# Adding late expert results into two planes, summing the other two planes behind the tiles, and shorter VectorE steps

## The chip, the cores and the metric

The kernel runs on one core of one Trainium2 chip. A core has five engines with one instruction queue each: TensorE (PE, matrix products; its weight loads are PEld), VectorE (DVE), ScalarE (ACT), GpSimd (POOL) and SyncE (SP, which here only issues transfers), and 16 DMA engines that move data between the chip's main memory and the on-chip SBUF. The metric is the device time of one execution, in microseconds (us).

## The reference, cut to what matters

64 sequences pass three stages. What counts for this change is which rows go where at the end:

```python
h = _L0_tok_ref(x, ...)                       # 5-tap convolution, relu, batch norm: (64, 121, 128)
h = h + attention(layernorm(h))               # 8 heads of 16, softmax over 121 positions
# mixture of experts over the 64*121 = 7744 tokens
tw = _routing_weights(layernorm(h), ...)      # (7744, 16): up to 2 of 4 groups x up to 2 of 4 experts
for e in range(16):
    out = out + tw[:, e:e+1] * ((silu(xf @ W1[e]) * (xf @ W3[e])) @ W2[e])   # hidden width 512
return h + out
```

A token has at most four experts with a weight above zero. The kernel computes only those.

## The kernel before, in words

**Attention and routing.** One loop of steps `n` goes over the 64 sequences; each step works on several sequences at different stages (scores of `n`, the transposed probabilities of `n-1`, the output product of `n-3`, the second layer norm of `n-7`, the router's product of `n-8`). VectorE, in `step` (from L1124): reads the router's logits of sequence `n-9` from PSUM (L1144), computes two small vectors from mean and `rstd` (`shift1`, L1185, and `rstd1`, L1187), and normalizes with `tensor_scalar` for the first norm (`xn`, L1190) and the second (`xn2`, L1195). GpSimd computes `rstd` for two steps at a time (L741, L743). Eight sequences are a routing group. VectorE spreads the routing of a group over five of the next eight steps (`route_part`). Then GpSimd scatters the group's token rows into `routed` in memory, one indirect transfer for each sequence and pick, 32 for a group and 256 in all (L770), four of them per step; a small instruction, `group_marker` (L759), stands ahead of each group.

**Experts.** The rows in `routed` are sorted by expert and worked off in tiles of 512 rows. Here they are 37. The expert stage starts when six of the eight groups are scattered. For a tile, TensorE computes four chunks `c` of the hidden layer: gate into `scores_ps`, up into `pt_ps`, both with two buffers, and a down product that lags by two chunks, each product as three matmuls of split operands (L920 to L922). ScalarE applies silu (L1086) and rounds the hidden chunk (L1067); VectorE multiplies gate and up (L1488, `hid`), computes the low half (L1453, `hid_lo`), the row weights (L1460 to L1468), and scales the finished rows (L1477). The gate product of chunk `c` waits for `hid` of chunk `c-2`.

**Planes.** The four picks of a token are written to four planes of `planes`, each 7744 x 128. The row number travels with the token: token + pick x 7744. GpSimd writes a tile's results with four indirect transfers of 128 rows (L788, in `add_rows`), two tiles behind. No row is written twice, so no transfer waits for another. Planes 1 to 3 are filled with zeros in the attention stage (L563), since not every token has four picks; plane 0 always has one.

**Order of the tiles.** `tiles` (L435) is called by each engine: 12 early tiles, four more that are sure to exist (`SURE_TILES` is 16), then rounds of four tiles under a condition, in a hardware loop, then `rest` single tiles, then `finish`. With 37 tiles the rounds cover tiles 16 to 35 and tile 36 is a rest.

**End.** When all rows have landed, SyncE loads the planes in four parts, one per quarter of the tokens, four planes each: 16 transfers of 968 KB into eight buffers (L629). VectorE adds each to the residual stream (L1520), and SyncE stores each finished part (L623).

## Time and profile before

| | us |
|---|---|
| median of 3 runs | 940.53 (939.9 to 941.44) |
| the profiled execution, its own time | 940.12 |
| its span, first to last instruction | 938.3 |
| PE busy | 733.1 |
| DVE busy | 743.4 |
| ACT busy | 584.4 |
| POOL busy | 540.2 |

The busy times overlap. The stages follow each other: convolution until about 62 us, attention and routing until about 504 us, the experts until about 887 us, the summing of the planes until the end. Each stage has its own limit, so the shares over the whole span say little.

### The profile page before, as it was taken

How to read it: one execution, taken by the hardware profiler on the slowest of the kernel's cores; microseconds unless marked ns; L12 is line 12 of the kernel's file. 1: busy time of each engine (PE TensorE's matmuls, PEld its weight loads, DVE VectorE, ACT ScalarE, POOL GpSimd, SP SyncE). 2: the span in 40 equal slices, each digit the busy share in tenths (PEclk: the TensorE clock that was granted, in tenths of full speed). 3: DMA queues.
4: the chain of work that ended last, by engine and by line, in shares of the span. 5: the costliest groups of instructions: out<-in, count | busy, mean ns of one | idle time of the engine just before them, and what ended most of it. 6: DMA issues, size and time to landing. Idle time of an engine off the chain costs nothing.

```text
span 938.3 us, 17531 instructions
## 1 busy us (share of the span) xinstructions
PE 733.1 (78%) x4700; PEld 548.7 (58%) x4700; DVE 743.4 (79%) x2151; ACT 584.4 (62%) x1500; POOL 540.2 (58%) x609
## 2 busy tenths in 40 slices
PE   6957888878786878787631799999999999998200
PEld 2315666656665666565521678888788888876200
DVE  0458998999999999999783688888788888886295
ACT  1437999979797989798511356666666666664100
POOL 2057655127777767787777777887445454544400
PEclk9978999999899999999855899999999999999655
DMA  8888764448332323232346997768766766663299
GB/s 217 345 328 316 261 208 185 171 148 282 102 89 63 84 56 87 61 99 65 82 113 235 372 325 253 281 231 355 298 249 213 256 217 247 231 232 107 87 424 366
DMA packets 59448, 195.67 MB, mean 209 GB/s; under 512 B 13236, under 2 KB 30189, under 8 KB 52333
## 3 DMA queue, kind: packets, MB, share of 16 engines
q1 hardware_dynamic: 42268, 164.34, 48.9%
q0 software_dynamic: 17104, 30.44, 10.6%
q8 instruction: 34, 0.56, 0.2%
q14 instruction: 42, 0.34, 0.1%
HBM read 109.73 MB, written 80.98 MB: 203 GB/s over the span
## 4 chain that ended last, share of the span: by engine, by line
PE 40%; POOL 17%; DVE 14%; issue 10%; DMA 8%; ACT 6%; SPq 3%; DVEq 0%; POOLq 0%; ACTq 0%
POOL routed L770 14%; DMA resid<-planes 4%; PE scores_ps L920 3%; PE scores_ps L921 3%; PE scores_ps L922 3%; PE pt_ps L921 3%; PE pt_ps L922 3%; PE pt_ps L920 3%; DVE row_low L1177 3%; PE proj_ps L813 2%; ACT probs L1021 2%; PE dve_ps L813 2%; PE act_ps L934 2%; PE dve_ps L950 2%; PE o_ps L922 2%
## 5 line engine op out<-in xcount | busy, mean ns | idle before, releaser
L770 POOL DMA_INDIRECT routed<-rows_all,slots x256 | 265.2, 1036 | 81.8 <-issue 81.8
L788 POOL DMA_INDIRECT planes<-resid,out_ids x148 | 155.2, 1049 | 39.5 <-issue 35.1
L1067 ACT ACTIVATE hid_hi<-resid 128x512 fp32r<-128x512 f32 x148 | 93.7, 633 | 109.1 <-DVE resid L1488 109.1
L1021 ACT ACTIVATE probs<-scores_ps,row_low 121x121 f32<-121x121 f32 x512 | 137.5, 408 | 2.1 <-DVE row_low L1177 1.8
L1488 DVE TENSOR_TENSOR resid<-resid,pt_ps 128x512 f32<-128x512 f32 x148 | 101.7, 687 | 42.0 <-PE pt_ps L922 32.8
L1453 DVE TENSOR_TENSOR hid_lo<-resid,hid_hi 128x512 fp32r<-128x512 f32 x148 | 102.7, 694 | 20.6 <-ACT hid_hi L1067 17.0
L1086 ACT ACTIVATE resid<-scores_ps 128x512 f32<-128x512 f32 x148 | 88.5, 598 | 36.7 <-PE scores_ps L922 35.0
L1050 ACT ACTIVATE v_heads<-act_ps,bv_heads,head_mask 128x121 f32<-128x121 f32 x256 | 101.4, 568 | 0.0
L841 PE MATMUL scores_ps<-v_heads,q_cm 64*121 64x484 f32 x256 | 70.1, 619 | 25.8 <-ACT probs L1021 24.4
L1177 DVE TENSOR_REDUCE row_low<-scores_ps 121x8 f32<-121x968 f32 x64 | 74.1, 1157 | 3.2 <-PE scores_ps L841 2.6
L866 PE MATMUL pt_ps<-ident,probs 121*121 121x121 f32 x512 | 75.0, 292 | 0.0
L1029 ACT ACTIVATE probs_t<-pt_ps 121x484 f32<-121x484 f32 x128 | 71.5, 660 | 1.5 <-PE pt_ps L866 1.5
L858 PE MATMUL o_ps<-probs_t,v_tok 121*32 121x121 f32 x1024 | 40.1, 273 | 41.1 <-DVE att L1170 41.1
L866 PEld LDWEIGHTS pt_ps<-ident,probs 121*121 121x121 f32 x512 | 62.7, 195 | 12.0 <-issue 12.0
L920 PE MATMUL scores_ps<-x_hi,w_slot 128*128 128x512 f32 x148 | 65.8, 445 | 4.6 <-issue 2.8
L754 POOL TENSOR_TENSOR marker<-eps_t 128x1 f32<-128x1 f32 x37 | 8.9, 240 | 93.6 <-DVE resid L1477 93.3
L921 PE MATMUL scores_ps<-x_lo,w_slot 128*128 128x512 f32 x148 | 59.5, 402 | 0.0
L922 PE MATMUL scores_ps<-x_hi,w_slot 128*128 128x512 f32 x148 | 59.2, 400 | 0.0
L921 PE MATMUL pt_ps<-x_lo,w_slot 128*128 128x512 f32 x148 | 59.0, 399 | 0.0
L922 PE MATMUL pt_ps<-x_hi,w_slot 128*128 128x512 f32 x148 | 58.8, 397 | 0.0
L920 PE MATMUL pt_ps<-x_hi,w_slot 128*128 128x512 f32 x148 | 58.5, 395 | 0.0
L858 PEld LDWEIGHTS o_ps<-probs_t,v_tok 121*32 121x32 f32 x1024 | 24.4, 109 | 51.9 <-issue 46.2
(220 smaller groups left out, 1904.9 us busy)
## 6 DMA issues: line engine op xcount, KB each, us to landing
w_slot<-halves_w SPq DMA_DIRECT2D x38, 1536.0 KB, 7.3
halves_w<-w_slot SPq DMA_DIRECT2D x14, 1536.0 KB, 6.0
rows_all<-routed SPq DMA_DIRECT2D x38, 328.0 KB, 7.0
planes<-zeros SPq DMA_DIRECT2D x12, 968.0 KB
w_raw<-expert_w SPq DMA_DIRECT2D x11, 768.0 KB, 8.4
conv_in<-planes SPq DMA_DIRECT2D x8, 968.0 KB, 13.8
resid<-planes SPq DMA_DIRECT2D x8, 968.0 KB, 19.1
routed<-pad_rows SPq DMA_DIRECT2D x16, 328.0 KB, 10.3
```

The costliest lines, as they stand in the source:

```text
L770: pool.indirect_dma_start(out=routed, out_offset=bass.IndirectOffsetOnAxis(ap=slots[:, g, i:i + 1], axis=0), in_=rows[:, g * R + i % R, :] ...
L788: pool.indirect_dma_start(out=planes, out_offset=bass.IndirectOffsetOnAxis(ap=out_ids[:, at, s:s + 1], axis=0), in_=y_rows[:, at, s, :], i ...
L866: mm = pe.transpose(pt_ps[0:SEQ, h // 4, (h % 4) * SEQ:(h % 4 + 1) * SEQ], probs[:, (u - 1) % 2, h, :], ident[0:SEQ, 0:SEQ])
L920: pe.matmul(ps, w_h, x_h, start=start, stop=False)
L921: pe.matmul(ps, w_h, x_l, start=False, stop=False)
L922: return pe.matmul(ps, w_l, x_h, start=False, stop=stop)
L1021: ex = nc.scalar.activation(probs[:, u % 2, h, :], scores_ps[0:SEQ, h // 4, (h % 4) * SEQ:(h % 4 + 1) * SEQ], ACT.Exp, bias=row_low[:, u % ...
L1050: cp = nc.scalar.activation(v_heads[:, u % 2, h, :], vT_ps, ACT.Identity, bias=bv_heads[:, h:h + 1], scale=head_mask[:, h:h + 1])
L1067: nc.scalar.activation(hid_hi[:, c, :], hid[:, c % 2, :], ACT.Copy).then_inc(hid_hi_done, 1)
L1177: nc.vector.tensor_reduce(row_low[:, p, :].rearrange("p (a h) -> p a h", a=2), scores_ps[0:SEQ, :, 0:4 * SEQ].rearrange("p a (h j) -> p a ...
L1453: nc.vector.tensor_tensor(hid_lo[:, c, :], hid[:, c % 2, :], hid_hi[:, c, :].bitcast(F32), ALU.subtract).then_inc(hid_ready, 1)
L1488: nc.vector.tensor_tensor(hid[:, c % 2, :], silu[:, c % 2, :], up_ps[c % 2], ALU.mult).then_inc(hid_done, 1)
```

## The change

Five edits:

1. Tiles 0 to 13 (`PLAIN_TILES` is 14) still write their rows to the plane of the pick. From tile 14 on, the row number is the token's own, plus 7744 for odd tiles, and the indirect transfer adds to what is in memory. Two tiles of one parity can hold the same token, so `add_rows` of tile `t` first waits until those of `t-2` have landed. All four planes are now filled with zeros (16 transfers, was 12).
2. Planes 2 and 3 are final once tiles 0 to 13 have landed. They are loaded and added in four portions, two parts each, behind the next four rounds of tiles (16 to 31), which now stand outside the hardware loop (`MID_ROUNDS`), for all engines.
3. At the end only planes 0 and 1 are loaded: eight transfers, eight additions, four stores.
4. VectorE reads the logits of four sequences with one instruction, and computes `shift1` and `rstd1` for two sequences at a time.
5. `xn` and `xn2` are computed by `scalar_tensor_tensor` with `rstd` as a broadcast tensor in place of `tensor_scalar` with two per-row scalars.

```diff
+MID_ROUNDS = 4
+LOOP_TILES = SURE_TILES + MID_ROUNDS * ROWS
+PLAIN_TILES = SURE_TILES - 2
+LOGIT_RING = 4
-ZEROED = (PICKED - 1) * PARTS
-SUM_RING = 8
+ZEROED = PICKED * PARTS
+ADDED_PLANES = 2
+SUM_RING = ADDED_PLANES * PARTS
+MID_RING = 2
+MID_SUMS = (PICKED - ADDED_PLANES) * PARTS
...
@@ tiles
+            if before_rounds is not None:
+                before_rounds()
+            for r in range(MID_ROUNDS):
+                with eng.If(SURE_TILES + r * ROWS < rounds_end):
+                    for u in range(ROWS):
+                        tile(SURE_TILES + r * ROWS + u, u)
+                if between is not None:
+                    between(r)
...
@@ sync
+            def load_mid(r):
+                if r == 0:
+                    plain_landed(sp)
+                for k in range(ADDED_PLANES, PICKED):
+                    i = r * (PICKED - ADDED_PLANES) + k - ADDED_PLANES
+                    if i >= MID_RING:
+                        sp.wait_ge(summed, i - MID_RING + 1)
+                    sp.dma_start(mid_part[i % MID_RING], plane_flat[k][:, r, :]).then_inc(plane_in[i % MID_RING], 16)
...
             for c in range(PARTS):
-                for k in range(PICKED):
-                    i = c * PICKED + k
-                    if i >= SUM_RING:
-                        sp.wait_ge(summed, i - SUM_RING + 1)
-                    sp.dma_start(plane_part[i % SUM_RING], plane_flat[k][:, c, :]).then_inc(plane_in[i % SUM_RING], 16)
+                for k in range(ADDED_PLANES):
+                    i = c * ADDED_PLANES + k
+                    sp.dma_start(plane_part[i], plane_flat[k][:, c, :]).then_inc(plane_in[i], 16)
...
@@ gpsimd
             def add_rows(t, u):
                 pool.wait_ge(y_rows_ready, t + 1)
+                if since(t, PLAIN_TILES + 2):
+                    pool.wait_ge(added[(u - 2) % ROWS], added_before(t - 2, u - 2) + 16 * SUB)
                 mark(t)
...
+                        pool.indirect_dma_start(out=planes, out_offset=to, in_=y_rows[:, at, s, :], in_offset=None,
+                                                compute_op=ALU.add).then_inc(landed, 16)
...
@@ tensor
-                    need(pe, logits_done, n - 9)
+                    if ok(n - 9) and (n - 9) % LOGIT_RING == LOGIT_RING - 1:
+                        pe.wait_ge(logits_done, (n - 9) // LOGIT_RING + 1)
...
@@ vector
-                if has3:
-                    nc.vector.tensor_tensor(logits[:, (u - 9) % R, :], logit_ps,
-                                            route_b, ALU.add).then_inc(logits_done, 1)
+                if has3 and (n - 9) % LOGIT_RING == LOGIT_RING - 1:
+                    first = (n - 9) % R - (LOGIT_RING - 1)
+                    nc.vector.tensor_tensor(logits[:, first:first + LOGIT_RING, :], logit_ps,
+                                            route_b.unsqueeze(1).broadcast_to([SEQ, LOGIT_RING, LOGITS]), ALU.add).then_inc(logits_done, 1)
...
-                    nc.vector.tensor_scalar(xn2[:, r2, :], resid[:, n - 7, :], mv[:, then, 1, 0:1], rstd[:, then, 1:2],
-                                            ALU.subtract, ALU.mult).then_inc(xn2_ready, 1)
+                    nc.vector.scalar_tensor_tensor(out=xn2[:, r2, :], in0=resid[:, n - 7, :], scalar=mv[:, then, 1, 0:1],
+                                                   in1=rstd[:, then, 1:2].broadcast_to([SEQ, D]),
+                                                   op0=ALU.subtract, op1=ALU.mult).then_inc(xn2_ready, 1)
...
+            def sum_mid(r):
+                if r == 0:
+                    dve.wait_ge(resid_in, 16)
+                for k in range(PICKED - ADDED_PLANES):
+                    i = r * (PICKED - ADDED_PLANES) + k
+                    sum_part(i, r, mid_part[i % MID_RING], plane_in[i % MID_RING], 16 * (i // MID_RING + 1))
+            tiles(dve, tile, finish, unrolled=True, between=sum_mid)
```

VectorE at the end of the round of tiles 16 to 19. Before, the last `hid_lo` of a tile is followed at once by the first `hid` of the next (here two tiles of the code that stands ahead of the loop; in the program's names `resid<-resid,pt_ps` is `hid`):

```order
L1453 TENSOR_TENSOR hid_lo<-resid,hid_hi 128x512
L1488 TENSOR_TENSOR resid<-resid,pt_ps 128x512
L1477 TENSOR_SCALAR resid<-dve_ps,w_row 128x128 x2
L1453 TENSOR_TENSOR hid_lo<-resid,hid_hi 128x512
L1488 TENSOR_TENSOR resid<-resid,pt_ps 128x512
L1477 TENSOR_SCALAR resid<-dve_ps,w_row 128x128 x2
L1453 TENSOR_TENSOR hid_lo<-resid,hid_hi 128x512
```

Of the changed kernel, the same place, with the line numbers of the changed file:

```order
L1538 TENSOR_TENSOR resid<-resid,pt_ps 128x512
L1527 TENSOR_SCALAR resid<-dve_ps,w_row 128x128 x2
L1500 TENSOR_TENSOR hid_lo<-resid,hid_hi 128x512
L473 UNCONDITIONAL_BRANCH
L1569 TENSOR_TENSOR rows_all<-rows_all,resid 128x1936 x2
L473 COMPARE_AND_BRANCH
L1538 TENSOR_TENSOR resid<-resid,pt_ps 128x512
L1527 TENSOR_SCALAR resid<-dve_ps,w_row 128x128 x2
L1500 TENSOR_TENSOR hid_lo<-resid,hid_hi 128x512
```

Two additions of 1936 columns now stand between the last `hid_lo` of a round and the first `hid` of the next tile, at four places.

SyncE at the end of the program, before:

```order
L629 DMA conv_in<-planes 128x1936 x4
L629 DMA resid<-planes 128x1936 x4
L629 DMA conv_in<-planes 128x1936 x4
L623 DMA out<-rows_all 128x1936
L629 DMA resid<-planes 128x1936 x4
L623 DMA out<-rows_all 128x1936 x3
```

And in the changed kernel:

```order
L663 DMA conv_in<-planes 128x1936 x4
L663 DMA resid<-planes 128x1936 x4
L659 DMA out<-rows_all 128x1936 x4
```

Eight loads and all waits for a free buffer among them are gone from the end.

## Rows read from the trace of the kernel before

**Rows 1.** Busy time by stretch: us, busy (instructions) of PE, PEld, DVE, ACT, POOL; clock, DMA share, GB/s
```profile
206.00:453.00 247.00, 199.34 (x1846) 151.84 (x1845) 230.25 (x905) 215.17 (x681) 191.45 (x206) 0.97 0.34 98
560.00:860.00 300.00, 297.24 (x1414) 239.38 (x1413) 250.31 (x517) 186.97 (x322) 173.03 (x191) 1.00 0.70 251
887.00:938.30 51.30, 0.00 (x0) 0.00 (x0) 34.80 (x16) 0.00 (x0) 0.00 (x0) 0.50 0.95 387
```

**Rows 2.** POOL's timeline, 205 to 454 us: start, length, instruction
```profile
205.98 0.19 POOL L759 TENSOR_TENSOR group_marker<-eps_t 128x1 f32<-128x1 f32 x1
255.71 0.18 POOL L759 TENSOR_TENSOR group_marker<-eps_t 128x1 f32<-128x1 f32 x1
...
405.19 0.18 POOL L759 TENSOR_TENSOR group_marker<-eps_t 128x1 f32<-128x1 f32 x1
...
453.25 0.18 POOL L759 TENSOR_TENSOR group_marker<-eps_t 128x1 f32<-128x1 f32 x1
```

**Rows 3.** VectorE's timeline in two attention steps, 270 to 280 us
```profile
270.74 1.16 DVE L1177 TENSOR_REDUCE row_low<-scores_ps 121x8 f32<-121x968 f32 x1
...
276.37 0.18 DVE L1144 TENSOR_TENSOR logits<-o_ps,rowp 121x20 f32<-121x20 f32 x1
276.47 0.28 DVE L1153 BATCH_NORM_STATS2 stat<-resid 121x6 f32<-121x128 f32 x1
...
277.34 1.15 DVE L1177 TENSOR_REDUCE row_low<-scores_ps 121x8 f32<-121x968 f32 x1
278.41 0.15 DVE L1185 SCALAR_TENSOR_TENSOR shift<-mv,rstd 121x1 f32<-121x1 f32 x1
...
278.54 0.40 DVE L1190 TENSOR_SCALAR xn<-dve_ps,mv,rstd 121x128 f32<-121x128 f32 x1
278.86 0.34 DVE L1195 TENSOR_SCALAR xn<-resid,mv,rstd 121x128 f32<-121x128 f32 x1
279.11 0.34 DVE L1201 SCALAR_TENSOR_TENSOR resid<-dve_ps,rstd,rowp 121x128 f32<-121x128 f32 x1
279.38 0.33 DVE L1207 SCALAR_TENSOR_TENSOR q_a<-proj_ps,colp,rope_sb 128x121 f32<-128x121 f32 x1
```

**Rows 4.** The expert stage around the end of a tile, 693 to 704 us
```profile
693.77 0.69 DVE L1488 TENSOR_TENSOR resid<-resid,pt_ps 128x512 f32<-128x512 f32 x1
694.11 0.60 PE L934 MATMUL act_ps<-ident,rows_all 128*128 128x128 f32 x4
...
696.63 0.39 PE L920 MATMUL scores_ps<-x_hi,w_slot 128*128 128x512 f32 x1
...
703.33 0.60 PE L934 MATMUL act_ps<-ident,rows_all 128*128 128x128 f32 x4
```

**Rows 5.** TensorE's timeline ahead of the last tile
```profile
861.40 0.47 PE L920 MATMUL scores_ps<-x_hi,w_slot 128*128 128x512 f32 x1 [2.85 <-issue]
```

**Rows 6.** PE alone in two stretches (columns as in rows 1), and a wait from 180 to 300 us
```profile
862.80:866.20 3.40, 3.40 (x11) 0.51 0.01 2
700.00:710.00 10.00, 10.00 (x50) 1.00 0.71 248
...
PE o_ps L858 <- DVE att L1170: 16.0, 13, 2.2
```

**Rows 7.** The end, 886 to 938 us: the loads on SP's queue, and VectorE
```profile
886.77 2.04 SPq L629 DMA_DIRECT2D conv_in<-planes  x4
...
891.48 4.46 DVE L1520 TENSOR_TENSOR rows_all<-rows_all,conv_in 128x1936 f32<-128x1936 f32 x2 [14.03 <-DMA conv_in<-planes]
...
908.55 2.18 DVE L1520 TENSOR_TENSOR rows_all<-rows_all,resid 128x1936 f32<-128x1936 f32 x1 [0.16 <-DMA resid<-planes]
...
928.48 4.50 DVE L1520 TENSOR_TENSOR rows_all<-rows_all,resid 128x1936 f32<-128x1936 f32 x2 [0.17 <-DMA resid<-planes]
```

**Rows 8.** Line L788: lengths in ns (min/median/max); from issue to landing
```profile
L788 POOL DMA_INDIRECT planes<-resid,out_ids x148: 954/959/1473, 588.2 to 883.8; - x148
...
DMA to landing us min/median/max: 2.2/6.3/11.2
```

More of the change, by code:

```diff
@@ L433, in rows_landed, with tiles @@
             return (b - u % 2) * 8 + 16
-        def tiles(eng, tile, finish, late=None, unrolled=False):
+        def tiles(eng, tile, finish, late=None, unrolled=False, before_rounds=None, between=None):
             for t in range(EARLY_TILES if unrolled else ROWS):
@@ L611, in late @@
                 sp.wait_ge(scattered[1], 16 * SCATTERS * (ROUTES - EARLY_GROUPS))
[L612 to L616 removed]
+            def load_mid(r):
[6 more added lines that the diff above has]
+                    sp.dma_start(mid_part[i % MID_RING], plane_flat[k][:, r, :]).then_inc(plane_in[i % MID_RING], 16)
+            rounds_end, rest = tiles(sp, load_tile, lambda t, u: load_tile(t, u % ROWS), late, unrolled=True, between=load_mid)
+            sp.wait_ge(summed, MID_SUMS)
+            sp.wait_ge(added_early, (EARLY_TILES - ROWS) * 16 * SUB)
+            for k in range(ROWS):
+                landed = (rounds_end - (EARLY_TILES - ROWS)) * (16 * SUB // ROWS)
                 if k < ROWS - 1:
@@ L799, in _ @@
             pool.wait_ge(table_ready, 1)
-            tiles(pool, tile, finish, unrolled=True)
+            tiles(pool, tile, finish, unrolled=True, before_rounds=lambda: plain_landed(pool))
         @block.tensor
@@ L1512, in finish, with sum_part @@
                 out_half(t - 1, u - 1, 1)
-            tiles(dve, tile, finish, unrolled=True)
-            dve.wait_ge(resid_in, 16)
-            for i in range(PARTS * PICKED):
-                here = resid_flat[:, i // PICKED, :]
-                dve.wait_ge(plane_in[i % SUM_RING], 16 * (i // SUM_RING + 1))
-                if i % PICKED:
-                    dve.wait_ge(summed, i)
-                nc.vector.tensor_tensor(here, here, plane_part[i % SUM_RING], ALU.add).then_inc(summed, 1)
+            def sum_part(i, c, part, landed, count):
+                here = resid_flat[:, c, :]
+                dve.wait_ge(landed, count)
+                if i:
+                    dve.wait_ge(summed, i)
+                nc.vector.tensor_tensor(here, here, part, ALU.add).then_inc(summed, 1)
+            def sum_mid(r):
[5 more added lines that the diff above has]
+            tiles(dve, tile, finish, unrolled=True, between=sum_mid)
+            for i in range(SUM_RING):
+                before = MID_SUMS // MID_RING if i < MID_RING else 0
+                sum_part(MID_SUMS + i, i // ADDED_PLANES, plane_part[i], plane_in[i], 16 * (before + 1))
 def lay_out(inputs):
```

80 lines of the change are left out of this document (47 added, 33 removed).

## The prediction

> **What bounds the kernel now.** I read the stages first, since no engine bounds the whole. The table of busy time by stretch [rows 1] is to be read for the column that is full. In the attention stage (206 to 453 us) VectorE is busy 230 of 247 us and GpSimd 191. GpSimd's 0.3 us between two scatters is also its own time, so it is fuller than it looks. In the expert stage (560 to 860 us) TensorE is busy 297 of 300 us at full clock and VectorE 250: TensorE is the bound, and VectorE has 50 us to spare over 32 tiles, some 1.5 us per tile. At the end (887 to 938.3) only transfers run, at 387 GB/s and 95% of the DMA engines, with 34.8 us of VectorE's additions beside them.
>
> Then GpSimd's timeline [rows 2], to see who paces the attention stage. The reader is to look at the distance of the group markers: 49.7 us for the first group, but 48.06 from 405.19 to 453.25, where nothing but scatters and GpSimd's own `rstd` stands between. 48.06 is the floor that GpSimd sets for a group of eight steps; what lies above it is VectorE's.
>
> **The end.** Before, the first load is issued at 886.77, the eighth addition (start 908.55, 2.18 long) ends at 910.73, and the sixteenth (928.48 + 4.50) at 932.98 [rows 7]. The span ends 5.3 us later, with the last store. The changed kernel loads and adds exactly the first eight, into the same eight buffers, and issues its last store after the eighth addition. So 932.98 - 910.73 = 22.3 us go. The eight loads may even land earlier, as eight others no longer queue behind them; I count nothing for it.
>
> Ahead of it SyncE waits for the last tile's rows. A plain transfer needs at least 2.2 us to land [rows 8]. The trace shows no adding one. It must read its target and write it: at best the same, at worst twice the median of 6.3, so between 0 and 6.3 us more; I take the 2.2 again, one more quiet trip. The end gives 22.3 - 2.2 = 20.1 us.
>
> **The sums behind the tiles.** What the end loses comes back in the expert stage: eight additions, in four blocks of two. Two in a row took 4.46 us [rows 7]. Each block stands on VectorE's queue between the last `hid_lo` of a round and the `hid` of the next tile's chunk 0. That `hid` starts at 693.77 in a steady tile, with no idle time ahead of it [rows 4]. Behind a block it starts at about 698.2 and ends at 698.9. The gate product of chunk 2 waits for it, since it writes the same PSUM buffer; it started at 696.63 [rows 4]. So TensorE stands 2.3 us, and VectorE's 1.5 us of slack per tile then take it back to its place: each later `hid` is ready before its gate product. Queued behind the blocked `hid` are also the scaled rows, for which TensorE's transpose waits more than 2 us later, so it comes free in time. Four blocks: 9.2 us.
>
> A stall has a second price. After TensorE had stood 2.85 us ahead of the last tile [rows 5], its clock was down, at 0.51, for 3.4 us [rows 6]: half speed, 1.7 us lost. Shorter waits do not always do it: in the attention stage TensorE waits 13 times up to 2.2 us for `att` [rows 6], and the clock of that stage is 0.97 over all. 2.3 us lies between. I take two drops of four, 3.4 us. The bounds: nothing at all if something lets TensorE run ahead, and 4 x (4.46 + 1.7) = 24.6 us if no slack counts and each block is followed by a drop. I take 9.2 + 3.4 = 12.6 us.
>
> What these blocks wait for is on time. SyncE issues the loads of a round behind those of its last tile, two tiles before VectorE comes to the addition, some 18 us; a load of this size in a queue of eight takes up to 14 us. They add 7.9 MB to about 150 us in which the DMA engines are 70% busy [rows 1], to about 85%. Behind them on SyncE's queue stand the weights of the next tile, three tiles ahead of need. Were this cover gone, TensorE would wait for weights as at a late load, some 5 us per round. The branches around the rounds replace the loop's.
>
> **The adding scatters.** GpSimd has 0.96 us per transfer and 0.3 between, with a marker 5.4 us per tile, of a tile's 9.22 us (703.33 - 694.11, [rows 4]). Where an adding transfer costs GpSimd no more, it is hidden. The wait for `t-2` looks at transfers issued two tiles before, 18 us; the longest landing was 11.2 [rows 8]. Behind that wait stand only later rows, with four buffers. What an adding transfer costs GpSimd no row shows: from 0 more up to the spare 3.8 us per tile it is free, and I take 0.
>
> **The attention stage.** The removed VectorE time, by distance from start to start [rows 3]: the logits take 0.10 us (276.37 to 276.47), gone in three of four steps, with 60 more columns in the fourth: 0.06 to 0.075, I take 0.06. `shift1` and `rstd1` take 0.13 (278.41 to 278.54), halved: 0.065. `xn` as `tensor_scalar` takes 0.32 (278.54 to 278.86); the nearest `scalar_tensor_tensor` on the same PSUM source, L1201, takes 0.27: 0.05. `xn2` takes 0.25 (278.86 to 279.11) and gains nothing. Together 0.175 us per step. It counts only where VectorE is full: long steps of 6.6 us (270.74 to 277.34) and more, with routing work, are five of eight; in the other three ScalarE or the products decide. From the first routing to the marker at 453.25 there are six such groups: 6 x 5 x 0.175 = 5.2 us. GpSimd's floor allows 453.25 - 205.98 - 5 x 48.06 = 7.0 us in five of them, so most of it can be taken. After 453 GpSimd's scatters alone decide and nothing is gained. Bounds: 2 us (only the excess of the first groups counts) to 8 us. I take 5.
>
> For `xn2` a rule of the Trainium skill speaks against the change ("VectorE: DVE Perf Modes", section "The perf-mode tier table (the rule you actually need)"): an fp32 `tensor_scalar` in SBUF runs two elements per cycle, a two-tensor operation one; from its 1227 and 2293 ns for 2048 columns, 128 columns would cost an estimated 67 ns more, and the gain of 5 us would be 3. The trace does not bear it out at this width: 0.34 us long and 0.25 us apart, as for the one-per-cycle forms beside it [rows 3].
>
> The four more zero transfers (3.9 MB) fall where the DMA engines are 34% busy [rows 1]: nothing.
>
> **Sum.** Against the profiled execution's own 940.12 us: -22.3 + 2.2 + 12.6 - 5 = -12.5, 927.6 us. The median of the runs is 0.4 higher, 940.53, so 928.0.
>
> **The rivals.**
> *The sums pass cheaply.* No clock drops, attention gains 8 us, landing unchanged: -22.3 + 9.2 - 8 = -21, 919. For it: the waits up to 2.2 us at nearly full clock. Against: the one stall above 2.3.
> *The leaner steps give nothing*, since GpSimd's scatters pace the attention stage whatever VectorE does: the change does not do what it says there. -12.5 + 5 gives 933. For it: 191 us plus gaps of 247. Against: markers up to 2 us above the floor.
> *A block costs TensorE its full length and a clock drop*: 24.6 us in place of 12.6, with 4.4 for the landing and 2 gained ahead: +4.7, 945, slower. It decides from 6.3 us per block, where the rest of the sum (-25.1) is used up. For it: no idle time ahead of `hid`. Against: 2.9 us between the old `hid` and the gate product.
> *The adding scatter is slow on GpSimd.* Place: 23 tiles from 14 on. It decides from (9.22 - 0.4) / 4 = 2.2 us per transfer with its gap, 1.26 now. At 2.5 a tile takes 10.4, 23 tiles are 27 us late, less nothing: 928 + 27 = 955, slower. For it, a sentence of the Trainium skill ("DMA: Bandwidth & Descriptors", "Rules for kernel authors"): the accumulate reads its destination and writes it later, so each row makes two trips; by that the landing, and not GpSimd's time, would grow. Against: GpSimd would have to work almost twice as long for the same 128 rows.
>
> **Numbers.** Forecast 0.45 (own range 922 to 933), cheap sums 0.2, nothing in the attention stage 0.17, full blocks 0.08, slow scatters 0.10. 918 to 938 leaves out the two slower ones and the edge of the cheap one, about 0.2. A difference under 0.2% (1.9 us) counts as none. Faster: the first three, 0.82, and the mild half of the full blocks, less what may hide: 0.83. Same 0.03. Slower 0.14.
>
> **What would show it.** In the changed profile: eight additions behind the last landing, the span ending some 29 us after the first load of planes; four gaps of about 2.3 us on TensorE, one tile pitch each in four, released by VectorE's `hid`, and a clock under 1.0 behind about half of them; transfers of `add_rows` still near 1.0 us; the marker of the sixth group 3 to 7 us earlier than 453; `xn2` at 0.34 us. Wrong would be: gaps of over 4 us, waits of GpSimd for `t-2`, a marker that does not move, or waits of VectorE for the loaded planes between the tiles.

## The result, and the profile after

The changed kernel takes 934.9 us (median of 10 runs, 933.76 to 939.05) against 941.0 us for the kernel before (10 runs beside them, 938.44 to 942.82). The ratio is 0.9946, with a 95% interval of 0.9929 to 0.9962: faster by 5.1 us, between 3.6 and 6.7. The forecast was 928.0, 12.5 us faster. The direction held, and the time lies inside the wide range of 918 to 938, but outside the forecast's own 922 to 933. The size did not hold: less than half of the gain came.

The profiled execution of the changed kernel took 934.74 us, with a span of 933.0 against 938.3. Its windows answer to [rows 1] (us, busy time and instructions of PE, PEld, DVE, ACT, POOL; granted clock, DMA share, GB/s):

```profile
206.00:453.00 247.00, 204.08 (x1863) 156.03 (x1862) 226.11 (x844) 215.75 (x683) 192.79 (x207) 0.95 0.39 116
560.00:860.00 300.00, 291.42 (x1353) 232.72 (x1352) 254.38 (x500) 178.75 (x309) 209.00 (x183) 0.98 0.84 270
901.30:933.00 31.70, 0.00 (x0) 0.00 (x0) 17.40 (x8) 0.00 (x0) 0.00 (x0) 0.50 0.94 375
710.00:720.00 10.00, 9.04 (x36) 7.10 (x37) 8.83 (x20) 6.03 (x11) 7.06 (x5) 0.83 1.00 371
```

The reader is to see three things. In 560 to 860 TensorE does fewer matmuls in the same 300 us (1353, it was 1414), so the expert stage has become longer. GpSimd is busy 209 us there, it was 173: its transfers have become dearer. And at the end the DMA share is 0.94 with only eight additions beside it: what is short there is the DMA engines, not VectorE.

The time is best followed from mark to mark. Where the stages begin and end, from the timelines of PE, DVE and SP of the changed kernel (start, length, instruction):

```profile
503.58 1.12 PE L976 MATMUL act_ps<-ident,rows_all 128*128 128x128 f32 x4 [22.70 <-DMA rows_all<-routed]
885.79 1.13 DVE L1527 TENSOR_SCALAR resid<-dve_ps,w_row 128x128 f32<-128x128 f32 x4 [1.88 <-PE dve_ps L992]
901.24 1.93 SPq L663 DMA_DIRECT2D conv_in<-planes  x4
923.13 2.18 DVE L1569 TENSOR_TENSOR rows_all<-rows_all,resid 128x1936 f32<-128x1936 f32 x1 [1.11 <-DMA resid<-planes]
```

The same first mark in the kernel before:

```profile
507.77 1.12 PE L934 MATMUL act_ps<-ident,rows_all 128*128 128x128 f32 x4 [20.40 <-DMA rows_all<-routed]
```

The last scaled rows of the kernel before end at 877.45:

```profile
876.32 1.13 DVE L1477 TENSOR_SCALAR resid<-dve_ps,w_row 128x128 f32<-128x128 f32 x4 [1.89 <-PE dve_ps L950]
```

That gives:

| stretch | before | after | difference | forecast |
|---|---|---|---|---|
| start to the first tile's transpose | 507.77 | 503.58 | -4.2 | -5 |
| first tile to the last scaled rows | 369.7 | 383.3 | +13.7 | +12.6 |
| last scaled rows to the first load of planes | 9.3 | 14.3 | +5.0 | +2.2 |
| first load of planes to the end | 51.5 | 31.8 | -19.8 | -22.3 |
| span | 938.3 | 933.0 | -5.3 | -12.5 |

These are differences between two single profiles. How steady the second row is can be seen from the other profiles of this case. Six kernels have the expert code of the kernel before, and their stage took 366.4 to 369.7 us; four have that of the changed kernel, and theirs took 383.3 to 384.3. The means, 367.9 and 383.8, lie 15.8 apart, so that the 13.7 is on the small side.

### The profile page after: what moved, and what is told of

Same layout as the page of the kernel before. It is cut to its first block, busy times and chain, and to the rows that moved or that the text cites. A ratio compares the mean times of both kernels' runs of the same rounds, so it can differ in the third digit from the quotient of the medians.

```text
span 933.0 us, 16993 instructions
## 1 busy us (share of the span) xinstructions
PE 742.5 (80%) x4700; PEld 555.6 (60%) x4700; DVE 731.8 (78%) x2039; ACT 585.1 (63%) x1500; POOL 595.7 (64%) x610
## 3 DMA queue, kind: packets, MB, share of 16 engines
q1 hardware_dynamic: 42844, 168.30, 50.1%
## 4 chain that ended last, share of the span: by engine, by line
PE 40%; DVE 21%; ACT 11%; POOL 10%; issue 10%; DMA 6%; SPq 1%; DVEq 1%; POOLq 0%; ACTq 0%
POOL routed L804 7%; ACT probs L1063 4%; DVE row_low L1220 3%; PE pt_ps L964 3%; PE pt_ps L963 3%; PE scores_ps L962 3%; PE scores_ps L964 3%; PE scores_ps L963 3%; PE pt_ps L962 3%; PE proj_ps L854 2%; ACT v_heads L1092 2%; PE dve_ps L854 2%; DMA resid<-planes 2%; PE dve_ps L992 2%; ACT probs_t L1071 2%
## 5 line engine op out<-in xcount | busy, mean ns | idle before, releaser
L830 POOL DMA_INDIRECT planes<-resid,out_ids x92 | 151.2, 1644 | 25.4 <-issue 22.8
L828 POOL DMA_INDIRECT planes<-resid,out_ids x56 | 57.1, 1019 | 15.0 <-issue 13.0
L964 PE MATMUL pt_ps<-x_hi,w_slot 128*128 128x512 f32 x148 | 60.2, 407 | 0.0
L962 PE MATMUL pt_ps<-x_hi,w_slot 128*128 128x512 f32 x148 | 59.5, 402 | 0.0
L890 PEld LDWEIGHTS proj_ps<-cm,attn_sb 128*128 128x128 f32 x128 | 19.8, 195 | 58.4 <-ACT cm L1084 50.1
```

What stands on the lines that cost most here:

```text
L830: pool.indirect_dma_start(out=planes, out_offset=to, in_=y_rows[:, at, s, :], in_offset=None, compute_op=ALU.add).then_inc(landed, 16)
L962: pe.matmul(ps, w_h, x_h, start=start, stop=False)
L964: return pe.matmul(ps, w_l, x_h, start=False, stop=stop)
```

## The experiments

### What a block of two additions costs, and what a single one does

In the changed kernel each block of two additions is followed by a gap on TensorE. These are VectorE's row of the first block, and TensorE's four gaps (the bracket is the idle time before the instruction and who ended it):

```profile
705.15 0.69 DVE L1500 TENSOR_TENSOR hid_lo<-resid,hid_hi 128x512 fp32r<-128x512 f32 x1 [0.18 <-ACT hid_hi L1109]
705.76 4.45 DVE L1569 TENSOR_TENSOR rows_all<-rows_all,resid 128x1936 f32<-128x1936 f32 x2
710.13 0.68 DVE L1538 TENSOR_TENSOR resid<-resid,pt_ps 128x512 f32<-128x512 f32 x1
...
710.96 0.47 PE L962 MATMUL scores_ps<-x_hi,w_slot 128*128 128x512 f32 x1 [1.97 <-DVE resid L1538]
...
711.90 0.63 PE L962 MATMUL pt_ps<-x_hi,w_slot 128*128 128x512 f32 x1
...
751.67 0.47 PE L962 MATMUL scores_ps<-x_hi,w_slot 128*128 128x512 f32 x1 [1.97 <-DVE resid L1538]
...
792.52 0.47 PE L962 MATMUL scores_ps<-x_hi,w_slot 128*128 128x512 f32 x1 [1.97 <-DVE resid L1538]
...
833.67 0.47 PE L962 MATMUL scores_ps<-x_hi,w_slot 128*128 128x512 f32 x1 [1.97 <-DVE resid L1538]
```

The gap is where the prediction put it, and 1.97 us where it said 2.3. But the first is followed by matmuls of 0.63 us in place of 0.39: the clock is down. The windows of 10 us behind the other three blocks say the same as that of 710 to 720:

```profile
750.00:760.00 10.00, 8.29 (x31) 6.33 (x32) 8.69 (x18) 5.66 (x10) 6.80 (x5) 0.83 0.93 345
790.00:800.00 10.00, 7.91 (x30) 5.69 (x29) 8.66 (x17) 5.16 (x10) 5.96 (x5) 0.83 0.86 319
830.00:840.00 10.00, 7.88 (x30) 5.66 (x29) 8.85 (x15) 4.44 (x8) 4.66 (x4) 0.83 0.75 220
```

A mean of 0.83 over 10 us is some 3.4 us at the lower level (1.2 GHz in place of 2.4), 1.7 us lost. Four gaps are 7.9 us and four such drops 6.8: 14.7 us. The distance from one tile's first transpose to the next says the same more directly: it is 9.22 us in a steady tile and 13.05 to 13.21 in the four tiles behind a block, 3.8 to 4.0 more, 15.8 in all. (The difference of the two stages, 13.7, is smaller since the kernel before loses some 2 us more than the changed one elsewhere: 1.1 in tiles 16 and 17, which take 9.84 and 10.28 us there, and 1.0 in the first twelve.) So the questions were whether the additions alone are at fault or the loads too, and whether a shorter delay avoids the drops.

**One addition behind every second tile.** The same eight additions, apart:

```diff
-MID_ROUNDS = 4
-LOOP_TILES = SURE_TILES + MID_ROUNDS * ROWS
+MID_ROUNDS, MID_TILES = 8, 2
+LOOP_TILES = SURE_TILES + MID_ROUNDS * MID_TILES
...
-                for k in range(PICKED - ADDED_PLANES):
-                    i = r * (PICKED - ADDED_PLANES) + k
-                    sum_part(i, r, mid_part[i % MID_RING], plane_in[i % MID_RING], 16 * (i // MID_RING + 1))
+                sum_part(r, r // 2, mid_part[r % MID_RING], plane_in[r % MID_RING], 16 * (r // MID_RING + 1))
```

> The changed kernel with its eight additions behind the tiles taken one by one, each behind two tiles (eight rounds of two tiles instead of four rounds of four). Theory A (a block of two additions overruns the 2.9 us that stand between a hid and the gate product that waits for it, and the stall of 1.97 us then brings TensorE's clock down for 3.4 us): one addition of 2.17 us fits into them, no gap on TensorE and no drop of the clock in tiles 16 to 31, the expert stage shorter by 4 x 3.9 = 15.7 us, time 934.9 - 15.7 = 919, at worst 922. Theory B (the stage is slower because of the added traffic: the loads of planes and the adding transfers): the same traffic, time 933 to 937. Theory C (each block costs its own length wherever it stands, since VectorE is nearly full): 8 x 2.17 = 17.4 us of cost stays, time 933 to 938.

Measured: 929.4 us (928.07 to 936.59), ratio 0.9894 (0.9864 to 0.9925). That lies above what the first theory wanted (919) and below the other two (933 to 938). TensorE's waits in 690 to 860 us of this kernel (us in total, times, longest), and one of its eight such gaps:

```profile
PE dve_ps L990 <- ACT conv_in L1119: 9.2, 8, 1.3
...
714.03 0.66 PE L990 MATMUL dve_ps<-ident,conv_in 128*128 128x128 f32 x4 [1.14 <-ACT conv_in L1119]
```

and its window of the whole stage:

```profile
560.00:860.00 300.00, 290.46 (x1376) 233.22 (x1375) 257.39 (x510) 181.31 (x314) 214.72 (x187) 1.00 0.85 273
```

The clock is 1.00 throughout, so the drops are gone. But a second wait has come in their place: eight times 1.12 to 1.32 us, 9.2 us together. It is not the `hid` of the prediction. ScalarE works in order, its `hid_hi` waits for VectorE's late `hid`, and the copy of the down product (L1119), which stands behind it, is late for TensorE's transposes. A single addition of 2.2 us is enough for that; the gate product no longer waits.

**Additions of 8 columns, and without planes 2 and 3.** The loads and every wait stay, the additions behind the tiles do next to nothing (their output leaves planes 2 and 3 out):

```diff
                     dve.wait_ge(summed, i)
+                if i < MID_SUMS:
+                    here, part = here[:, 0:8], part[:, 0:8]
                 nc.vector.tensor_tensor(here, here, part, ALU.add).then_inc(summed, 1)
```

> The changed kernel whose eight additions behind the tiles work on 8 columns instead of 1936, so that planes 2 and 3 are left out of the output but for those columns; loads, waits and adding transfers stay. Theory A (VectorE's additions alone slow the expert stage): no gap and no clock drop in tiles 16 to 31, time 934.9 - 15.7 = 919. Theory B (traffic): 933 to 937. Theory C predicts 918 here as well. So this run tells A and C from B, and the spread one A from C.

Measured: 921.31 us (919.12 to 923.72), ratio 0.9786 (0.976 to 0.9813). That is 2 to 3 us above what both theories that blame the additions wanted (919 and 918), and far below the traffic's 933 to 937. TensorE's waits of 560 to 860 us:

```profile
PE scores_ps L962 <- issue: 2.9, 1, 2.9
PE dve_ps L992 <- ACT conv_in L1121: 0.7, 2, 0.4
```

The stage takes 366.6 us (507.69 to 874.29), which lies among the 366.4 to 369.7 of the six kernels with the expert code of before. It does so with the DMA engines 0.86 busy in 560 to 860 us, where the changed kernel has 0.84. So the 7.9 MB of loads and the dearer transfers cost the expert stage nothing, and VectorE's additions cost all that the stage lost: 16.7 us against this kernel, whose loops are the changed kernel's, and 15.8 between the means.

**Half additions, one behind each tile.** If the length of the single delay is what counts, additions of 968 columns should pass unseen (the edit against the kernel with single additions, shortened):

```diff
-MID_ROUNDS, MID_TILES = 8, 2
+MID_ROUNDS, MID_TILES = 16, 1
...
-MID_RING = 2
+MID_RING, HALF = 4, PART // 2
...
```

> The sums of planes 2 and 3 in sixteen half parts of 968 columns, one behind each of the sixteen tiles 16 to 31, through a ring of four half slots; all else as in the changed kernel. Theory A (what counts is the length of VectorE's single delay against a slack that each tile has: a whole addition of 2.2 us behind every second tile cost a TensorE gap of 1.14 us eight times, so a half addition of about 1.1 us costs nearly none): no gap over 0.4 us in tiles 16 to 31, TensorE's granted clock 1.00 there, pitch of two tiles 18.5 us, 929.4 - 8 x 1.1 = 920.5 us, between 919 and 923. Theory B (VectorE has no slack worth the name, so 17.6 us of additions cost the same however they are cut): eight to sixteen gaps of about 0.6 us, 928 to 931 us, as with whole parts.

Measured: 935.53 us (935.01 to 937.42), ratio 0.9956 (0.9939 to 0.9972). Neither theory: it is 6 us slower than with whole additions. But the profile does not show what the second theory says. TensorE's timeline before tile 17, then SyncE's:

```profile
668.81 0.40 PE L962 MATMUL proj_ps<-hid_hi,w_slot 128*128 128x512 f32 x1
679.05 1.11 PE L974 MATMUL act_ps<-ident,rows_all 128*128 128x128 f32 x4 [9.85 <-DMA rows_all<-routed]
...
645.39 0.33 SPq L582 DMA_DIRECT2D rows_all<-routed  x1
667.63 0.33 SPq L645 DMA_DIRECT2D resid<-planes  x1
668.80 0.34 SPq L574 DMA_DIRECT2D w_slot<-halves_w  x1
669.94 0.33 SPq L582 DMA_DIRECT2D rows_all<-routed  x1
```

One stall of 9.85 us, not many small ones. SyncE runs some tiles ahead. With a load behind each tile, the first of them, and its wait until all plain transfers have landed, stood on SyncE ahead of tile 17's rows: nothing goes out between 645.39 and 667.63, and the rows for the next tile are asked for when TensorE already needs them. In the changed kernel that wait stands three tiles later.

**The same, three tiles later** (against the halves above, shortened).

```diff
-MID_ROUNDS, MID_TILES = 16, 1
+MID_ROUNDS, MID_TILES, MID_LAG = 20, 1, 3
...
             def load_mid(r):
+                r -= MID_LAG
+                if not 0 <= r < MID_SUMS:
+                    return
```

(and the same in the additions).

> As e7_halves (sixteen half additions of 968 columns), but both the loads and the additions stand three tiles later, behind tiles 19 to 34. In e7_halves the first load, with its wait for the plain transfers to land, stood on SyncE ahead of tile 17's loads, and TensorE waited 9.85 us at 679.05 for those rows. Theory A (that one wait, 9.85 us and some 1.5 us at half clock behind it, is all that the halves cost; the half additions themselves are hidden, as the 9.86 us of TensorE work in each 10 us of that run say): 935.5 - 11.4 = 924 us, between 921 and 926, no TensorE gap over 0.5 us and granted clock 1.00 in tiles 16 to 34. Theory B (the additions' VectorE time comes out of the stage anyway, as the total of 17.6 us, of which e1_spread paid some 8): 928 to 931 us.

Measured: 922.91 us (921.56 to 927.89), ratio 0.9839 (0.9811 to 0.9866). It is the fastest version here that leaves nothing out, some 15 us faster than the kernel before and, by the two ratios, 10 faster than the changed one. TensorE's waits in 560 to 850 us, and the window:

```profile
PE dve_ps L993 <- ACT conv_in L1122: 1.4, 7, 0.3
...
560.00:860.00 300.00, 294.58 (x1389) 235.00 (x1388) 258.74 (x522) 180.96 (x316) 221.42 (x189) 1.00 0.86 273
```

VectorE adds the same eight times 1936 columns, now sixteen times 968. TensorE's waits that can be named are 1.4 us in all, and the stage takes 371.6 us (503.49 to 875.06) against 383.3. So how the additions are cut decides most of their cost, and in the first form of the halves the one misplaced wait cost the rest. But a half addition is not free. TensorE's first transposes of two tiles that follow each other:

```profile
714.42 0.60 PE L977 MATMUL act_ps<-ident,rows_all 128*128 128x128 f32 x4
723.99 0.60 PE L977 MATMUL act_ps<-ident,rows_all 128*128 128x128 f32 x4
```

The distance is 9.57 us, and 9.56 to 9.63 at all fifteen such places behind the first half addition, where a tile without one takes 9.22. That is 0.35 us a tile, spread over gaps of TensorE too small to be listed, and accounts for the 5.0 us by which the stage is longer than with the narrow additions (371.6 for 366.6). By the same measure whole additions apart cost 9.6 us (376.2) and blocks of two 16.7 (383.3).

### What the adding transfers cost

In the changed kernel, the plain transfers (L828) and the adding ones (L830) of the same 128 rows (length in ns, min/median/max), each with its time from issue to landing:

```profile
L828 POOL DMA_INDIRECT planes<-resid,out_ids x56: 963/970/1501, 584.1 to 665.1; - x56
DMA to landing us min/median/max: 2.2/5.3/6.5
...
L830 POOL DMA_INDIRECT planes<-resid,out_ids x92: 1558/1560/1959, 671.5 to 897.5; - x92
DMA to landing us min/median/max: 3.2/5.8/12.5
```

An adding transfer holds GpSimd for 0.6 us more, and lands 1.0 us later at the least. The time to landing is counted from the transfer's start, so 0.6 of the 1.0 is the same time once more. The test keeps tiles, planes and waits and takes the adding off (later results then overwrite earlier ones, so the output lacks them):

```diff
-                        pool.indirect_dma_start(out=planes, out_offset=to, in_=y_rows[:, at, s, :], in_offset=None,
-                                                compute_op=ALU.add).then_inc(landed, 16)
+                        pool.indirect_dma_start(out=planes, out_offset=to, in_=y_rows[:, at, s, :], in_offset=None).then_inc(landed, 16)
```

> The changed kernel whose transfers from tile 14 on write instead of add (their sums over the picks are left out), with all waits kept. Theory A (an adding transfer costs GpSimd 1.56 us instead of 0.96, which is hidden until the last two tiles, where eight of them stand on the path): from VectorE's last scaled row to the first load of planes 9.3 us as before the change instead of 14.3, nothing changes in tiles 16 to 35, time 934.9 - 5 = 930. Theory B (the adding transfers' memory traffic also slows the expert stage or the last loads): more than 7 us faster. Theory D (the longer way to the first load comes from the landing of an addition in memory, not from GpSimd): 1 to 2 us of the 5 are landing, GpSimd's length unchanged.

Measured: 929.18 us (928.41 to 933.57), ratio 0.9886 (0.9858 to 0.9914), 5.7 us below the changed kernel. The same line and the first load of planes in this kernel:

```profile
L830 POOL DMA_INDIRECT planes<-resid,out_ids x92: 954/960/1382, 670.3 to 892.5; - x92
DMA to landing us min/median/max: 2.2/5.5/6.6
...
885.01 1.13 DVE L1526 TENSOR_SCALAR resid<-dve_ps,w_row 128x128 f32<-128x128 f32 x4 [1.88 <-PE dve_ps L991]
...
895.19 2.00 SPq L663 DMA_DIRECT2D conv_in<-planes  x4
```

From the last scaled rows (886.14) to the first load it is 9.05 us, in the changed kernel 14.32, before 9.32. The four gaps of TensorE are still 1.97 us. GpSimd's last transfer, of the changed kernel and of the kernel before:

```profile
897.48 1.57 POOL L830 DMA_INDIRECT planes<-resid,out_ids  x1 [0.30 <-issue]
```

```profile
883.83 0.96 POOL L788 DMA_INDIRECT planes<-resid,out_ids  x1 [0.31 <-issue]
```

In both kernels GpSimd still has eight transfers to send from 2.6 us before the last scaled row is written. The last of them ends 12.1 us behind it in the changed kernel (899.05) and 7.3 before (884.79): 4.8 us, or 8 x 0.6. From there to the first load it is 2.2 us against 2.0 before and 1.7 in the kernel without the adding, so that the landing gives 0.2 to 0.5 us. The adding costs about 5 us in this one place alone. In the tiles ahead GpSimd has room, as the prediction said: the stage takes 384.05 us without the adding too. The Trainium skill ("DMA: Bandwidth & Descriptors", "Rules for kernel authors") has an accumulate read its destination and write it later. A landing that is later by 0.2 to 0.5 us agrees with that, if weakly; nearly all of the price in this case was GpSimd's own time.

### What ends the kernel

The changed kernel's last addition ends at 925.31, 24.1 us after the first load, as the eighth addition did before. But the span ends 7.7 us behind it, with the last store, not 5.3. Twelve transfers of 0.99 MB leave at 375 GB/s and a DMA share of 0.94. Leaving out two of the four stores tests it (output parts 0 and 1 are not written):

```diff
-            for c in range(PARTS):
+            for c in range(2, PARTS):
                 store_part(c)
-            sp.wait_ge(out_done, 16 * PARTS)
+            sp.wait_ge(out_done, 16 * (PARTS - 2))
```

> The changed kernel with the stores of output parts 0 and 1 left out (half of the output is not written). Theory A (the end is bound by the DMA engines: twelve transfers of 0.99 MB at about 428 GB/s): two transfers fewer take up to 4.6 us off, as far as the last addition, which then sets the end with the 5.3 us behind it that the kernel before shows, allows: 2.5 to 4.6 us faster, 930.3 to 932.4 us; the last store lands about 5.3 us after the last addition (7.7 in the changed kernel). Rival (the end hangs on VectorE's eight additions, and a store takes what it takes): no difference, 934 to 936 us, and the last store still 7 to 8 us behind the last addition.

Measured: 930.63 us (929.5 to 934.45), 4.3 us below the changed kernel. The stores of the changed kernel, of this one, and of the kernel before (time from issue to landing, min/median/max):

```profile
L659 SPq DMA_DIRECT2D out<-rows_all x4: 332/338/343, 910.3 to 925.3; - x4
DMA to landing us min/median/max: 7.2/11.7/15.2
```

```profile
L659 SPq DMA_DIRECT2D out<-rows_all x2: 343/343/343, 923.9 to 928.5; - x2
DMA to landing us min/median/max: 3.7/4.3/4.8
```

```profile
L623 SPq DMA_DIRECT2D out<-rows_all x4: 332/385/434, 901.8 to 933.0; - x4
DMA to landing us min/median/max: 4.9/16.9/22.1
```

The end follows the DMA engines. With two stores fewer the span ends 4.2 us behind the last addition (some 5.3 were expected), and the stretch from the first load to the end is 27.3 us (905.38 to 932.7) in place of 31.8. The rival falls.

### The two halves of the change, and the attention stage

**The lean steps alone, and all but the lean steps.** One kernel is the kernel before with the normalizations as `scalar_tensor_tensor`, one logits addition for four sequences, and `shift1` and `rstd1` for two. The other is the changed kernel with these three taken back. Their edit, shortened:

```diff
-                if has3:
-                    nc.vector.tensor_tensor(logits[:, (u - 9) % R, :], logit_ps,
-                                            route_b, ALU.add).then_inc(logits_done, 1)
+                if has3 and (n - 9) % LOGIT_RING == LOGIT_RING - 1:
+                    first = (n - 9) % R - (LOGIT_RING - 1)
...
-                    nc.vector.tensor_scalar(rstd1[:, p:p + 1], rstd[:, then, 0:1], 1.0, None, ALU.add).then_inc(shift1_done, 1)
+                    if (n + 3) % NORM_LAG == 0:
+                        pair = slice(then, then + NORM_LAG)
...
-                    nc.vector.tensor_scalar(xn2[:, r2, :], resid[:, n - 7, :], mv[:, then, 1, 0:1], rstd[:, then, 1:2],
-                                            ALU.subtract, ALU.mult).then_inc(xn2_ready, 1)
+                    nc.vector.scalar_tensor_tensor(out=xn2[:, r2, :], in0=resid[:, n - 7, :], scalar=mv[:, then, 1, 0:1],
...
```

> The kernel before with edits 4 and 5 alone (logits by four, shift1 and rstd1 by two, xn and xn2 by scalar_tensor_tensor). Theory A: they bring the marker of the sixth group from 453.3 to 448, and the expert stage starts 4 to 5 us earlier: time 941.0 - 4.5 = 936.5. Theory E (part of the 5.3 us came from somewhere else, such as the zero transfers or the other code): less than 3 us, 938 to 941.

> The changed kernel with the lean VectorE steps of the attention stage (edits 4 and 5) taken back, so that edits 1 to 3 stand alone. Theory A (the two halves of the change are independent; the lean steps alone measured 934.6 against 941.5): edits 1 to 3 are worth nothing by themselves, 940 to 943 us, ratio to the kernel before 0.999 to 1.002. Theory B (the halves share a limit, so that the lean steps' gain is mostly lost once the adding transfers and blocks are there, and edits 1 to 3 bring 3 to 6 us by themselves): 935 to 938 us.

Measured: 934.58 us with the lean steps alone, ratio 0.993 (0.9907 to 0.9953), 6.6 us faster; 940.69 us with all the rest, ratio 1.0007 (0.9988 to 1.0027). So the whole measured gain of the change goes with the lean steps, and moving the sums, with the adding transfers, brought nothing on balance: in the table, -19.8 at the end against +13.7 and +5.0.

**Each lean step alone.**

> The kernel before with edit 4 alone (both normalizations as scalar_tensor_tensor with a broadcast operand). Of the 14 us that all lean steps take off VectorE in forty steps (4.3 in the normalizations, 4.6 in the logits, 5.2 in shift and rstd), the normalizations are three tenths. Theory A (the gain goes by the VectorE time removed, whichever step): 0.3 x 6.5 = 2.0 us faster than before, 938 to 940 us. Theory B (the normalization heads the chain to TensorE's transposes and carries most of the gain): 4 to 6 us faster, 935 to 937 us. Theory C (the normalizations' time is hidden): no difference.

> The kernel before with the logits part of edit 5 alone (one addition of 121x80 behind four sequences in place of four of 121x20, which takes 4.6 us off VectorE in forty steps). All lean steps together measured 6.9 us, the normalizations alone nothing (0.4 us). Theory A (the rest goes by the VectorE time removed, 4.6 against 5.2): 3 us faster, 936 to 938 us. Theory B (the pairs of shift and rstd, which stand ahead of TensorE's transposes, carry all): no difference, 939 to 941. Theory C (the logits addition, which three of four steps now lack, carries all): 5 to 7 us faster, 933 to 935.5.

> The kernel before with the other part of edit 5 alone (shift and rstd for two sequences at once, every second step, which takes 5.2 us off VectorE in forty steps). Theory A (by VectorE time removed): 3 us faster, 936 to 938 us. Theory B (the pairs carry all of the gain): 5 to 7 us faster, 933 to 935.5. Theory C (the logits carry all): no difference, 939 to 941.

| alone | VectorE time removed in 40 steps | ratio to before | in us |
|---|---|---|---|
| normalizations (10 runs) | 4.3 us | 0.9999 (0.9981 to 1.0018) | -0.1 |
| logits four at a time (12) | 4.6 us | 0.9969 (0.9954 to 0.9985) | -2.9 |
| shift and rstd in pairs (12) | 5.2 us | 0.9961 (0.994 to 0.9981) | -3.7 |
| all three (6) | 14 us | 0.993 (0.9907 to 0.9953) | -6.6 |

The removed time is the difference of the busy times of these groups between two profiles. The three gains add up to the whole. By the times, the edit that shortens instructions brought nothing that could be measured (the 2.0 us of proportional gain lie just outside the interval), and the two that take instructions away brought it all.

That the removed VectorE time is what brought it, is shown only in part. The stretch that the edits touch, from VectorE's first normalization to GpSimd's sixth marker, took 384.2, 385.4 and 387.0 us in the kernels without any lean step and 381.0 to 383.5 in the eight with all three: some 3.3 us between the means, half of the 6.6. And the single edits do not follow their times there: it took 383.3 us with the normalizations alone, 387.5 with the logits alone and 384.8 with the pairs alone. The kernels with the logits or the pairs alone were shorter than the kernel before in stretches that no edit touches: VectorE's first normalization starts at 66.4 and 66.1 us (69.0 before), the expert stage takes 367.4 and 366.4 (369.7 and 368.2 in its two profiles), and from the first load to the end it is 50.3 and 50.1 (51.5 and 51.3). The kernel with the normalizations alone, which brought nothing, is like the kernel before at the start and the end: 68.9 and 51.8. With one profile each, these runs cannot tell whether that is chance or comes with the changed program by another way than VectorE's time. So the split over the three edits is one of times alone, and its cause stays open.

### The kernel before, once more

> The kernel before once more, for a second profile of it. In its first profile the first matmuls of the convolution ran at 0.79 us each until 17.2 us and at 0.48 us from then on; in the changed kernel's profile they sped up at 12.3 us, and all behind came 2.1 us earlier. Theory A (that point differs from execution to execution of any kernel): the switch may fall at either place, and the stretch from VectorE's first normalization to its sixth GpSimd marker is 384.3 us again, within 0.7. Theory B (it is a property of the kernel): the last statistics of the convolution start at 57.7 us again and the first normalization at 69.0.

Measured: 940.15 us, span 938.3 again. The stretch to the sixth marker was 385.4 us, 1.2 more than in the first profile (384.2), outside the 0.7 allowed. Its expert stage took 368.2 us, and 9.34 and 51.2 us follow to the first load and to the end, so the large terms of the table stand to within 1.5 us.

The start is less steady. The first full convolution product and VectorE's first normalization, in the kernel before and then in the changed one:

```profile
12.54 4.74 PE L813 MATMUL dve_ps<-conv_in,conv_sb 128*128 128x484 f32 x6
69.04 0.40 DVE L1190 TENSOR_SCALAR xn<-dve_ps,mv,rstd 121x128 f32<-121x128 f32 x1
```

```profile
12.27 2.90 PE L854 MATMUL dve_ps<-conv_in,conv_sb 128*128 128x484 f32 x6
66.94 0.34 DVE L1235 SCALAR_TENSOR_TENSOR xn<-dve_ps,mv,rstd 121x128 f32<-121x128 f32 x1
```

No edit touches this stretch, yet 2.1 us of the table's -4.2 stand there. In the second profile of the kernel before it is 69.1 again, which speaks for the kernel. But the changed kernel without two of its stores shows 68.86 and the kernel with narrow additions 69.08, while the changed kernel without the lean steps shows 66.64. Of fourteen profiles five lie at 68.9 to 69.1 and nine at 66.1 to 67.0, with kernels of either family in both. So it does not follow the edits, though fourteen profiles, one of each program but for the kernel before, cannot tell whether it goes with the execution or with the program.

What it is, the traces show nearly. Their records of TensorE's granted clock begin, at full speed, at 15.8 to 16.5 us in the five late profiles and at 10.2 to 11.9 in the nine early ones, which is where the convolution's products go from 0.79 to 0.48 us each. The ratio of the two, 1.65, is close to the 0.63 to 0.39 behind the gaps. That points at the lower level of the clock ahead of the first record; it is not shown, as there is no record of that time.

## Why the prediction missed

- **The gap behind a block**: right in place, releaser and size (1.97 us for 2.3, four times), and TensorE went back to its pace, as said.
- **The clock behind it**: mis-sized. Two drops of four were taken, all four came: 3.4 us forecast, 6.8 found. In the four kernels with such blocks all sixteen gaps of 1.97 us were followed by a drop. The evidence for half was waits up to 2.2 us in a stage whose mean clock is 0.97, and it was read from the mean, not from the rows behind the waits. A mean of 0.97 over 247 us is just what four drops of 3.4 us leave, and four there are; the first stands right behind the wait of 2.19 us:

```profile
240.71 0.62 PE L858 MATMUL o_ps<-probs_t,v_tok 121*32 121x121 f32 x16 [2.19 <-DVE att L1170]
...
241.66:245.07 3.41, 3.41 (x20) 3.41 (x19) 3.24 (x16) 3.41 (x13) 2.61 (x3) 0.50 0.18 50
```

  Of the five waits of 1.94 to 2.19 us in this stretch, three are followed by such a drop and two, at 291.12 and 390.09, are not. So half was no bad reading of the attention stage; why all came in the expert stage stays open. The sum for the stage, +12.6 for 13.7, looks better than its terms, by luck: 1.3 us too much for the gaps, 3.4 too little for the drops and 1.1 for what else a block costs (15.8 in all), against some 2 us by which the rest of the stage was shorter than before.
- **GpSimd's cost of an adding transfer, taken as 0**: this step failed. The working asked whether GpSimd could keep pace, and 1.56 + 0.3 us per transfer does, under the 2.2 it gave as the limit. But behind the last tile nothing hides it. Eight transfers of the last two tiles stand on the path to the first load, and each costs 0.6 us, 4.8 together: +5.0 where the prediction had +2.2, all of that for the landing, which gave 0.2 to 0.5. The rival of slow scatters had the direction of the cost and not its place.
- **"The span ends 5.3 us later, with the last store"**: this step failed too. The distance of 5.3 us was taken over from a kernel whose stores stand further apart: when its last one went, at 933.01, the first two had landed or were just landing (921.46 and 933.17), and one was on its way. With eight loads fewer between them, all three earlier stores are still on their way when the last goes at 925.33 (they land at 925.50, 927.83 and 930.21): 7.7 us. -19.8 in place of -22.3. The same [rows 7] were read for VectorE alone, while the 0.95 DMA share of [rows 1] stood beside them.
- **The attention stage**: -5 forecast, -6.6 measured with the lean steps alone; in the profiles 5.3 at the sixth marker (447.97 for 453.25), of which 2.1 lie before the stage, so 3.2 within it. That the total came near the 5 is in part luck: only some 3.3 us are found where the prediction put them. The normalization was given 0.05 of 0.175 us per step and brought nothing measurable by the times; the profiles do not confirm the split. For the other normalization the rule of the Trainium skill ("VectorE: DVE Perf Modes", "The perf-mode tier table (the rule you actually need)") would have made the step dearer; its rows were 0.34 us before and 0.34 after, so the trace does not bear it out at 128 columns.

In sum, against -12.5: +2.8 on the path to the first load, +2.5 at the end, +1.1 in the expert stage and +0.8 ahead give, to rounding, the -5.3 of the two spans. None of the rivals fits either. By its time, 933, the one without any gain from the leaner steps comes nearest, but the leaner steps are what the gain goes with; and the dear transfers of the last one were placed in the tiles, where they are hidden.

## What to carry to other kernels

Work that is moved into an engine's slack should come in pieces shorter than the slack of one tile, and how it is cut can count more than how much it is: against the narrow additions, the same columns cost 16.7 us of the expert stage in blocks of 4.45 us, 9.6 in pieces of 2.2 and 5.0 in pieces of 1.16. A dearer transfer that is hidden in every tile is not hidden behind the last one, so each added cost is to be priced once in the steady loop and once on the path to the end. When a chain is shortened, the number that stood behind it (here 5.3 us to the last landing) has to be worked out anew from the queue, not taken over. And whoever adds a load to a queue that runs ahead must ask what that load waits for, and which later load stands behind it: here 9.85 us at one place.

## What the runs showed of the hardware

- An adding indirect transfer of 128 rows takes 1.56 us of GpSimd against 0.97 for a plain one. Behind that it lands 0.4 us later at the least (3.2 us from its start against 2.2).
- Each of sixteen TensorE gaps of 1.97 us in the expert stages of four kernels was followed by 3.4 us at half clock, while eight gaps of 1.12 to 1.32 us were followed by none. In the attention stage of the kernel before, three of five waits of 1.94 to 2.19 us were.
- The first convolution products ran at 0.79 us each until about 17 us in five profiles and at 0.48 from some 12 us on in nine, worth 2.1 to 2.8 us. The trace's clock records begin, at full speed, at the same places.
- Taking small instructions of 0.15 to 0.18 us off VectorE brought 6.6 us (2.9 + 3.7) by the times, for 9.8 us of busy time in forty steps, some 15.7 (an estimate) in all sixty-four; some 3.3 us of it are found in the stretch they were taken from. Shortening an instruction of 0.40 us to 0.34 in each step brought nothing that could be measured.
